# Second attention: the product with the values on the whole array, and the normalisation of 13 steps on GpSimd

### Which function is being tuned?

```
# x: (16, 112, 256), context: (16, 375, 192); 16 heads of 64 in the first layer
x = attn(ln(x, g1, b1), ln(x, g1, b1), Wq1, Wk1, Wv1, Wo1, bo1) + x
x = attn(ln(x, g2, b2), context, Wq2, Wk2, Wv2, Wo2, bo2) + x     # the second attention
x = geglu_ff(ln(x, g3, b3), Wp, bp, Wf, bf) + x
x = second_layer(x, context)                                      # attention of 16 heads of 16, then a feed-forward

def attn(xq, xc, ...):
    scores = einsum('bnhd,bshd->bhns', q, k) * 64 ** -0.5
    out = einsum('bhns,bshd->bnhd', softmax(scores), v)           # AV
    return out.reshape(B, N, 1024) @ Wo + bo
```

### What does the change do?

AV of a step becomes three matmuls on all 128 columns of the array: the values of both heads (128 columns) are held, and the probabilities of both heads (224 columns) pass. The result has 128 x 224 elements, of which the two diagonal blocks are used; ScalarE and VectorE take each block with an instruction of its own. In steps 0 to 12 GpSimd multiplies the probabilities by the reciprocals, between the weight remainders that it makes in the same stretch; VectorE does so in steps 13 to 15. VectorE waits for GpSimd before it writes over the reciprocals of two steps ago. 

```diff
@@ -493,10 +493,14 @@
     nc.gpsimd.memset(k.b_P[:, :, S:SP], 0.0).then_inc(k.pad2_set, 1)
     norm_pool(nc, pool, k, 1, 0, B)
     add_row(1, 1)
-    lo("ctx1", "wo2a", "wo2b")
-    lo("wk3", "wv3", "wp0", "wp1", "wp2", "wp3", "wfa", "wfb")
+    lo("ctx1")
+    between = {2: ["wo2a"], 3: ["wo2b"], 4: ["wk3", "wv3"], 5: ["wp0"], 6: ["wp1"], 7: ["wp2"], 8: ["wp3"], 9: ["wfa"],
+               10: ["wfb"]}
+    for w in range(POOL_NORM):
+        b_pool_norm(nc, pool, k, w)
+        lo(*between.get(w, ()))
     norm_pool(nc, pool, k, 2, 0)
-    pool.wait_ge(k.b_norm, B_STEPS)
+    pool.wait_ge(k.b_norm, B_STEPS - POOL_NORM)
     hi_lo("wq3")
     pool.wait_ge(k.b_av, U * B)
     nc.gpsimd.memset(k.d_P[:, :, :, S:SP].rearrange("p q j n -> p (q j) n"), 0.0).then_inc(k.pad3_set, 1)
@@ -695,6 +699,7 @@
 Q_BANK = [6] + [7] * (U - 1)
 AHEAD = 3
 K_BANK = [0, 2, 0, 4, 5] + [2 * ((n - AHEAD + 1) % 2) for n in range(5, B_STEPS)]
+POOL_NORM = 13
 V_STEP = {7: 6, 8: 7, 9: 8, 11: 9, 12: 10, 13: 11}
 V_BANK = [1, 3, 1, 2, 3, 0] + [2 * ((w + 1) % 2) + 1 for w in V_STEP]
 
@@ -770,7 +775,10 @@
 
 
 def b_tensor_turn(nc, pe, k, w):
-    pe.wait_ge(k.b_norm, w + 1)
+    if w < POOL_NORM:
+        pe.wait_ge(k.b_norm_pool, w + 1)
+    else:
+        pe.wait_ge(k.b_norm, w + 1 - POOL_NORM)
     if w == 0:
         pe.wait_ge(k.pad2_set, 1)
         pe.wait_ge(k.b_kl_done, 5)
@@ -790,11 +798,8 @@
     pe.wait_ge(k.b_v_out, 2 * NS * t + NS * (u // 4 + 1))
     pe.wait_ge(k.b_ol_done, w)
     for s in range(NS):
-        for j in range(2):
-            h = 2 * u + j
-            ins = nc.tensor.matmul(k.bank[6][64 * j:64 * j + 64, 0:N], k.b_v[:, s, h * DH:(h + 1) * DH],
-                                   k.b_PT[:, w % 2, j, s * N:(s + 1) * N], start=(s == 0), stop=(s == NS - 1),
-                                   tile_position=(0, 64 * j))
+        ins = nc.tensor.matmul(k.bank[6][:, 0:2 * N], k.b_v[:, s, 2 * u * DH:2 * (u + 1) * DH],
+                               k.b_PT[:, w % 2, :, s * N:(s + 1) * N], start=(s == 0), stop=(s == NS - 1))
     ins.then_inc(k.b_av, 1)
 
 
@@ -863,12 +868,24 @@
 def b_vector_norm(nc, dve, k, w):
     p = w % 2
     dve.wait_ge(k.b_exp, 2 * w + 2)
+    if w >= 2:
+        dve.wait_ge(k.b_norm_pool, min(w - 1, POOL_NORM))
     nc.vector.reciprocal(k.b_rc[:, p, :], k.b_sm[:, p, :]).then_inc(k.b_rcp, 1)
+    if w < POOL_NORM:
+        return
     dve.wait_ge(k.b_rcp, w + 1)
     for j in range(2):
         at = k.b_P[:, 2 * (w % B_BUFS) + j, 0:S]
         ins = nc.vector.tensor_scalar(at, at, k.b_rc[:, p, j:j + 1], None, ALU.mult)
     ins.then_inc(k.b_norm, 1)
+
+
+def b_pool_norm(nc, pool, k, w):
+    pool.wait_ge(k.b_rcp, w + 1)
+    for j in range(2):
+        at = k.b_P[:, 2 * (w % B_BUFS) + j, 0:S]
+        ins = nc.gpsimd.tensor_scalar(at, at, k.b_rc[:, w % 2, j:j + 1], None, ALU.mult)
+    ins.then_inc(k.b_norm_pool, 1)
 
 
 def b_scalar_turned(nc, act, k, w):
@@ -891,13 +908,17 @@
 
 def b_scalar_heads(nc, act, k, w):
     act.wait_ge(k.b_av, w + 1)
-    nc.scalar.activation(k.b_oh[:, w % U, :], k.bank[6][:, 0:N], ACT.Copy).then_inc(k.b_oh_done, 1)
+    for j in range(2):
+        r = slice(64 * j, 64 * j + 64)
+        nc.scalar.activation(k.b_oh[r, w % U, :], k.bank[6][r, j * N:(j + 1) * N], ACT.Copy).then_inc(k.b_oh_done, 1)
 
 
 def b_vector_heads(nc, dve, k, w):
-    dve.wait_ge(k.b_oh_done, w + 1)
-    nc.vector.tensor_tensor(k.b_ol[:, w % U, :], k.bank[6][:, 0:N], f32(k.b_oh[:, w % U, :]), ALU.subtract
-                            ).then_inc(k.b_ol_done, 1)
+    for j in range(2):
+        r = slice(64 * j, 64 * j + 64)
+        dve.wait_ge(k.b_oh_done, 2 * w + j + 1)
+        ins = nc.vector.tensor_tensor(k.b_ol[r, w % U, :], k.bank[6][r, j * N:(j + 1) * N], f32(k.b_oh[r, w % U, :]), ALU.subtract)
+    ins.then_inc(k.b_ol_done, 1)
 
 
 
```

More of the change, by code:

```diff
@@ L100, in semaphores @@
         "b_norm b_turned b_pt_act b_pt_dve b_av b_oh_done")
-    k.b_ol_done, k.b_y_mm = sem(
-        "b_ol_done b_y_mm")
+    k.b_ol_done, k.b_y_mm, k.b_norm_pool = sem(
+        "b_ol_done b_y_mm b_norm_pool")
     k.c_value_mm, k.c_gate_mm, k.c_gelu, k.c_hidden, k.c_hh, k.c_hl = sem(
```

### What did one profiled run look like?

One profiled execution on the slowest core, in us unless ns is written; L12 is line 12 of the kernel. 1 busy time (PEld: TensorE's weight loads), 2 busy tenths in 40 slices (PEclk: granted clock), 3 DMA queues, 4 the chain that ended last, 5 costly groups with the idle time before them and its releaser, 6 DMA issues.

```text
span 215.5 us, 4704 instructions; the slowest of 8 cores (211.1 to 215.5 us)
## 1 busy us (share of the span) xinstructions
PE 203.3 (94%) x1752; PEld 169.7 (79%) x1752; DVE 138.9 (64%) x298; ACT 144.2 (67%) x401; POOL 76.2 (35%) x64
## 2 busy tenths in 40 slices
PE   7799998998999999999999999799999999989994
PEld 7699976886887877778777788699977666668993
DVE  2636476652357999976886777734357888595532
ACT  2527789948267888886885676454547989577661
POOL 1300838672860165744430132600039900011300
PEclk9999999999999999999999999999999999999999
DMA  4899999960200004100000810330132000000001
GB/s 133 204 321 336 280 298 373 305 225 0 89 8 3 0 0 126 73 0 3 0 3 2 316 78 0 73 74 2 27 66 54 3 0 3 2 5 0 3 0 43
DMA packets 5426, 19.01 MB, mean 88 GB/s; under 512 B 1134, under 2 KB 1708, under 8 KB 4252
## 3 DMA queue, kind: packets, MB, share of 16 engines
q1 hardware_dynamic: 5404, 18.72, 28.6%
HBM read 16.93 MB, written 0.23 MB: 80 GB/s over the span
## 4 chain that ended last, share of the span: by engine, by line
PE 74%; DVE 8%; ACT 7%; issue 6%; POOL 1%; DVEq 0%; POOLq 0%; ACTq 0%
PE banks L236 15%; PE banks L222 9%; PE banks L227 8%; PE banks L223 8%; PE banks L795 5%; PE banks L781 5%; PE banks L1132 4%; PE banks L767 4%; PE banks L1291 4%; PE banks L616 3%; PE banks L1117 2%; ACT a_probs L653 2%; PE banks L1150 2%; DVE d_probsT L1254 2%; PE banks L290 1%
## 5 line engine op out<-in xcount | busy, mean ns | idle before, releaser
L859 ACT ACTIVATE b_probs<-banks,b_neg_max 112x375 f32<-112x375 f32 x32 | 18.1, 573 | 2.7 <-DVE b_neg_max L847 2.6
L236 PE MATMUL banks<-ctxT,wk_hi 128*128 128x378 f32 x60 | 18.7, 365 | 0.3 <-ACT b_probs L859 0.3
L276 POOL TENSOR_TENSOR ln_rstd<-ln_var_eps,minus_half 112x1 f32<-112x1 f32 (+1 forms) x6 | 3.8, 637 | 42.5 <-DVE ln_var_eps L262 42.5
L1235 ACT ACTIVATE d_probs<-banks,d_neg_max 112x375 f32<-112x375 f32 x32 | 18.1, 575 | 1.1 <-DVE d_neg_max L1223 1.1
L870 DVE TENSOR_SCALAR b_probs<-b_probs,b_rsums 112x375 f32<-112x375 f32 x32 | 17.2, 579 | 0.6
L1291 PE MATMUL banks<-ident 128*128 128x128 f32 x86 | 15.5, 345 | 1.6 <-POOL ident L465 1.6
L236 PE MATMUL banks<-wv_hi,ctxT 128*126 128x512 f32 (+1 forms) x54 | 16.3, 363 | 0.0
L1291 PEld LDWEIGHTS banks<-ident 128*128 128x128 f32 x86 | 14.2, 253 | 2.1 <-POOL ident L465 1.6
L1223 DVE TENSOR_REDUCE d_neg_max<-banks 112x2 f32<-112x750 f32 x16 | 14.9, 936 | 0.5 <-PE banks L1117 0.2
L847 DVE TENSOR_REDUCE b_neg_max<-banks 112x2 f32<-112x750 f32 x16 | 14.9, 930 | 0.3 <-PE banks L767 0.2
L819 ACT ACTIVATE b_k_hi<-banks 128x378 fp32r<-128x378 f32 x16 | 8.0, 499 | 9.8 <-PE banks L236 9.8
(11 more groups left out here) (174 smaller groups left out, 632.2 us busy)
## 6 DMA issues: line engine op xcount, KB each, us to landing
wp_raw<-in_wp SPq DMA_DIRECT2D x1, 2048.0 KB, 20.2
w_raw<-in_w SPq DMA_DIRECT2D x2, 1024.0 KB, 5.8
wk_raw<-in_wk SPq DMA_DIRECT2D x5, 256.0 KB, 7.3
wq_raw<-in_wq SPq DMA_DIRECT2D x4, 256.0 KB, 6.6
wv_raw<-in_wv SPq DMA_DIRECT2D x2, 512.0 KB, 9.6
wk_raw<-in_wk SPq DMA_DIRECT2D x1, 1024.0 KB, 14.9
wv_raw<-in_wv SPq DMA_DIRECT2D x1, 1024.0 KB, 19.1
wo<-in_wo SPq DMA_DIRECT2D x1, 1024.0 KB, 22.6
```

The costliest lines, as they stand in the source:

```text
L236: ins = nc.tensor.matmul(out, c if turned else w, w if turned else c, start=(i == 0), stop=(i == len(passes) - 1))
L859: nc.scalar.activation(k.b_P[:, 2 * (w % B_BUFS) + j, 0:S], k.bank[2 * p + j][0:N, 0:S], ACT.Exp, bias=k.b_nm[:, p, j:j + 1], accum_out=k. ...
L1235: nc.scalar.activation(k.d_P[:, i % 2, 2 * half + j, 0:S], k.bank[2 * half + j][0:N, 0:S], ACT.Exp, bias=k.d_nm[:, half, j:j + 1], accum_o ...
```

### What were the times without the change?

| | us |
|---|---|
| time, median of 3 runs | 216.65 (216.5 to 218.83) |
| profiled execution | 217.72, span of its slowest core 215.5 |
| TensorE busy in the span | 203.3 (94%) |
| VectorE, ScalarE, GpSimd busy | 138.9, 144.2, 76.2 |
| chain that ended last | TensorE 74%, VectorE 8%, ScalarE 7%, issue 6%, GpSimd 1% |

### Did it help?

Run time went up by 2.4%.

The changed kernel takes 223.27 us (median of 4 runs, 221.42 to 224.75), the kernel before 217.55 us beside it. The ratio is 1.0245, 95% interval 1.0183 to 1.0307: slower by 2.5%. In some executions cores show a lower granted clock and the time is longer, and every ratio in this document goes by the executions without that, so it is not the quotient of the two medians beside it. The measured time lies inside the predicted range, 0.9 us above the predicted 222.4 us.

The account below looks back on a forecast made before the run. The prediction took TensorE's nearly unbroken chain in the second attention as the bound. Its terms, +7.0 us passes, -1.0 us VectorE, +0.3 us evictions, gave +6.3 us, shaded to +5.8 us: 222.4 us, range 219.3 to 226.0.

Parts of the forecast that it names:

- The key step: AV in the second attention: two 64-column halves already run side by side, a pair every 0.098 us, costing one pass.
- the size of the passes: AV on TensorE: six records of 224 columns, 1.16 us a step against 0.72 us, +7.0 us over 16 steps.
- its rival: AV's six records cost no more than twelve, array-shape change gone, stage start cleared: 214 us; faster by over 1% 0.06.
- The term of the evictions: ScalarE evicts AV twice, 0.27 us more per step, showing only in the second attention's tail: +0.3 us.
- VectorE's relief: Normalisation off VectorE helps only at the second attention's start, where 1.98 us stand on the chain: -1.0 us.
- GpSimd was mis-sized: GpSimd's two products of about 0.9 us beside a 2.39 us remainder: 4.2 us, inside a 4 to 5 us step.
- idle that the longer AV would fill: Second attention: the sum of +6.3 us was shaded to +5.8 us for idle filled by the longer AV.

### Why was the prediction right in its sum, and wrong in three of its terms?

**The main cause.** The kernel became slower mainly because AV passes twice as many columns through TensorE, which bounded this stage. With the new AV alone, and the normalisation left on VectorE, the kernel took 223.97 us against 216.25 us before, a ratio of 1.0368 (1.0328 to 1.0408): no less than the whole change, 1.0245 (1.0183 to 1.0307). With only the matmuls of AV changed, it took 221.15 us against 217.32 us, and with half of their columns 215.56 us, which can't be told from before (ratio 0.9979, 0.9910 to 1.0048): the same three full-array matmuls cost 1.14 us a step with 224 columns, 0.66 us with 112. The column tiles of before passed 112 columns for both heads at once, in 0.73 us. In the stage alone the new matmuls cost 3.82 us, with the doubled evictions 6.35 us, and the whole change cost 6.16 us. GpSimd's products alone cost 3.20 us and are nearly hidden behind this.

**The key step held: the two halves of the array already ran side by side.** The prediction read this from spacing alone: twelve records started within 0.54 us, 0.098 us a pair, while a full-array record of 256 columns took 0.22 us. It forecast six records of 0.19 us each; after the change the six began 0.19 us apart, and with 112 columns 0.11 us. The single records in the trace before show it outright: the two heads' records of a pair begin 0.007 us apart, and the next pair 0.096 us later. The Trainium skill, page "TensorEngine Tiling (Array Packing)", section "Key Properties", says that tiles operate independently, so that different tiles can load weights and multiply in parallel; these starts agree.

**The step that failed first: the size of the passes.** Forecast was +0.44 us a step, +7.0 us. AV grew by 0.42 us as forecast, but in the chain the transposes behind it fell from 0.73 to 0.58 us, so a step in the middle cost 0.27 us more. Before, the array went from the column tiles of AV to the full array of the transposes; now the two have the same shape. The kernel before shows the price by itself, in the last steps of its chain (start us, us, what; L795 is AV, L781 the transposes, L236 full-array projections):

```profile
123.78 0.80 PE banks L795 x12
124.58 0.73 PE banks L781 x6
125.30 1.75 PE banks L236 x10
127.05 0.58 PE banks L781 x6
127.63 0.73 PE banks L795 x12
128.35 0.73 PE banks L781 x6
```

Six such transposes took 0.73 us behind AV and 0.58 us behind projections. The Trainium skill, page "TensorEngine Tiling (Array Packing)", section "Key Properties", says that changing the tiling mode drains the engine; these 0.15 us agree. The change into AV's column tiles cost about as much (an estimate): six pairs 0.096 us apart need 0.58 us, and their piece of the chain was 0.73 us. So the passes did double, from 0.58 to 1.14 us, and two changes of shape went; the prediction saw the doubling, counted one of the changes within AV's 0.72 us, and left out the one that the transposes paid. It named that saving only in its rival. Measured with only the matmuls changed, the passes cost the stage +3.82 us, not +7.0 us.

**The term of the evictions was too small.** Forecast was +0.3 us, in the tail. With VectorE normalising, two evictions instead of one lengthened the stage from 71.20 to 73.73 us, by 2.5 us. About 0.9 us of it was lost by AV of step 5 already (31.92 us after the stage's first scores against 31.03 us), where VectorE both normalises and evicts twice, and the rest fell in the last four steps. With GpSimd normalising, the second eviction cost nothing up to AV of step 11 (59.19 us against 59.17 us) and 1.35 us in the whole stage. In the last steps the chain goes round all engines (maxima, exponentials, evictions, copy, AV), so an instruction put into the round is paid there. The chain before lay on TensorE in those steps (the rows above), and the prediction took what lies off the chain as free. The other engines were only a little faster: with half of AV's columns and one eviction, AV and transposes took 0.21 us less a step, but the stage gained 1.41 us in all, and its chain then went through VectorE and ScalarE.

**VectorE's relief was not there.** Forecast was -1.0 us. In the whole change the stage takes 73.54 us, with the new AV and VectorE normalising 73.73 us: 0.2 us for 13 steps of work moved. What VectorE gave up at the start came back as a wait for GpSimd, whose first two products, 2.47 us, stood on the chain. The 1.98 us of VectorE's products on the chain before were mostly a wait as well, for a remainder of GpSimd that ran beside them: the same pair takes 0.74 us while GpSimd rests.

**GpSimd was mis-sized, and this is hidden only by the slower AV.** Forecast were 0.9 us a product and 4.2 us a step beside the weight remainder, inside the step. A product took 1.25 us, two and a remainder 4.8 us. Nor was the step 4 to 5 us long: before, it was 4.21 us on average from AV of step 0 to AV of step 11, so even the forecast 4.2 us had no room. With GpSimd's products alone, and AV as before, the stage took 3.20 us more and the kernel 220.68 us against 216.25 us, 1.0181 (1.0083 to 1.0280). The two losses do not add, 6.35 and 3.20 us make 6.16 us together, because both are paces of the same steps: AV of step 11 begins 59.40 us after the stage's first scores with the new AV alone (58.37 us with only its matmuls), 58.96 us with GpSimd's products alone, and 59.19 us with both; before it began at 56.13 us.

So the sum, +5.8 us against +6.16 us in the stage, is right by errors that cancel, which is luck: the passes 3.2 us too dear, the evictions 2.2 us too cheap, the relief 0.8 us too large, and 0.5 us taken off for idle that the longer AV would fill. This split takes the changes in one order, and the sizes hang on it: with GpSimd's products put in first they cost 3.20 us, the new matmuls then 1.61 us and the evictions 1.35 us.

### What carries over to other kernels?

Before column tiles are given up for the whole array, read the spacing of record starts: if two tiles' records begin in the time of one, the "half-used" array is already full, and a full-array product that throws half of its result away pays for every column. Count changes of the array's shape too, since the instructions behind a product can get cheaper. An engine that takes over work needs room for its whole step, with the work that it has, priced by that operation and not by another of about the same size; and a loss of its own can hide behind a bigger one, so each half of a change is to be tried alone.

### What did the runs show of the hardware?

A product with one value per partition costs GpSimd more than a subtraction of two tensors: 1.25 us for 112x375, against 0.93 us for 128x378 (mean of two) in the trace before; that is 3.3 ns for each element of a partition, against 2.3 ns in a remainder of 128x1024, 2.39 us.

A product of VectorE that begins beside a weight remainder of GpSimd waits for its end. With the new AV alone, products of VectorE took from 0.40 to 1.66 us each; timelines of GpSimd and of VectorE in that run:

```profile
83.40 2.37 POOL L411 TENSOR_TENSOR wp_lo<-wp_raw,wp_hi 128x1024 fp32r<-128x1024 f32 x1 [2.06 <-ACT wp_hi L390]
```

```profile
84.64 1.66 DVE L867 TENSOR_SCALAR b_probs<-b_probs,b_rsums 112x375 f32<-112x375 f32 x2
```

The pair of products, 0.74 us where GpSimd rests, takes 1.66 us and ends 0.5 us after GpSimd's remainder did (83.40 + 2.37 = 85.77 us). In all nine steps in which a product began beside a remainder, it ended 0.2 us after the remainder. The Trainium skill, page "SBUF — State Buffer", section "Who interferes with whom", says that VectorE in a two-port mode, which `tensor_scalar` can enter, and GpSimd lock each other out for a whole instruction; these rows agree on the waiting, and none shows in which mode the products ran. Taking the products off VectorE removed this wait, and gained 0.2 us of the stage, as GpSimd then had the work.
